# A decoder layer with 64 experts: four chunks routed later, the routing tables in pieces, the expert stage written out with weights in two transfers

**Trace summary.** One profiled execution on the slowest core, in us unless ns is written; L12 is line 12 of the kernel. 1 busy time (PEld: TensorE's weight loads), 2 busy tenths in 40 slices (PEclk: granted clock), 3 DMA queues, 4 the chain that ended last, 5 costly groups with the idle time before them and its releaser, 6 DMA issues.

```text
span 2257.5 us, 40979 instructions
## 1 busy us (share of the span) xinstructions
PE 1901.4 (84%) x9016; PEld 1275.8 (57%) x9017; DVE 1695.3 (75%) x3756; ACT 1185.1 (52%) x2140; POOL 1225.2 (54%) x905
## 2 busy tenths in 40 slices
PE   6994789898898989897998887998999989999600
PEld 2331446565555656566877754656777767777500
DVE  5796999998998999985699986114666655665488
ACT  3676678786776878774668652232333323333200
POOL 0000898787877878761127776564555544555400
PEclk9996799999999999998999989998999999999855
DMA  4344312212121221328962252224666667555487
GB/s 137 122 167 192 108 57 93 99 47 97 48 97 54 90 97 47 97 62 277 340 214 99 100 177 100 80 97 150 192 212 181 188 197 224 163 149 150 166 319 276
DMA packets 167589, 324.91 MB, mean 144 GB/s; under 512 B 21666, under 2 KB 112804, under 8 KB 156452
## 3 DMA queue, kind: packets, MB, share of 16 engines
q1 hardware_dynamic: 88260, 168.14, 23.1%
q10 hardware_dynamic: 51552, 78.65, 12.0%
q0 software_dynamic: 27648, 76.58, 9.2%
HBM read 173.61 MB, written 149.69 MB: 143 GB/s over the span
## 4 chain that ended last, share of the span: by engine, by line
PE 55%; DVE 21%; issue 9%; ACT 6%; DMA 5%; POOL 2%; ACTq 1%; DVEq 1%; SPq 0%; POOLq 0%
PE psum L1306 12%; DVE arena L1487 8%; PE psum L1318 7%; PE psum L1061 5%; PE psum L1028 5%; PE psum L1244 4%; PE psum L1299 3%; DMA arena<-d_outs 3%; PE psum L969 3%; DVE arena L1504 2%; PE psum L972 2%; ACT arena L726 2%; PE psum L1077 2%; PE psum L1257 2%; ACT psum L753 2%
## 5 line engine op out<-in xcount | busy, mean ns | idle before, releaser
L1487 DVE TENSOR_TENSOR_SCAN arena<-psum,arena 128x512 f32<-128x512 f32 x512 | 622.0, 1266 | 36.4 <-ACT psum L753 29.6
L598 POOL TENSOR_TENSOR arena<-arena 128x2048 f32<-128x2048 f32 x128 | 580.3, 4534 | 0.1
L636 POOL DMA_INDIRECT d_outs<-arena x320 | 306.8, 959 | 292.2 <-DVE arena L1822 193.9
L753 ACT ACTIVATE psum<-arena,a_neg 128x512 f32 (+1 forms) x512 | 350.4, 689 | 125.9 <-DVE arena L1487 122.3
L1028 PEld LDWEIGHTS psum<-s_ident,arena 128*128 128x128 f32 x2048 | 242.8, 145 | 302.8 <-ACT arena L726 114.5
L1061 PE MATMUL psum<-arena,s_ident 128*128 128x512 f32 x768 | 405.5, 611 | 0.0
L1028 PE MATMUL psum<-s_ident,arena 128*128 128x128 f32 x2048 | 312.3, 283 | 72.2 <-ACT arena L726 54.0
L1306 PE MATMUL psum<-arena 128*128 x1280 | 337.8, 387 | 12.1 <-DMA arena<-in_experts 10.3
L629 POOL DMA_INDIRECT d_rows<-arena,s_ct x256 | 249.5, 975 | 104.2 <-issue 77.7
L726 ACT ACTIVATE arena<-psum,s_ct 128x512 f32<-128x512 f32 x384 | 259.1, 675 | 49.1 <-PE psum L1028 36.1
L1813 DVE TENSOR_TENSOR arena<-arena,psum 128x128 f32<-128x128 f32 x320 | 92.2, 288 | 204.8 <-ACT arena L902 204.0
(11 more groups left out here) (210 smaller groups left out, 2790.2 us busy)
## 6 DMA issues: line engine op xcount, KB each, us to landing
d_rows<-arena SPq DMA_DIRECT2D x40, 1056.0 KB, 12.3
arena<-d_rows ACTq DMA_DIRECT2D x320, 132.0 KB
arena<-d_bc SPq DMA_DIRECT2D x128, 256.0 KB, 3.2
arena<-d_outs ACTq DMA_DIRECT2D x32, 1024.0 KB, 7.2
arena<-in_experts SPq DMA_DIRECT2D x64, 384.0 KB
arena<-d_delta SPq DMA_DIRECT2D x9, 1024.0 KB, 4.9
arena<-d_xc SPq DMA_DIRECT2D x9, 1024.0 KB, 7.8
arena<-d_sz SPq DMA_DIRECT2D x9, 1024.0 KB, 7.0
```

What stands on the lines that cost most here:

```text
L598: nc.gpsimd.tensor_tensor(c_dbx[:, n % 2, :].rearrange("p (g t) -> p g t", g=DG), c_u[:, c % 2, :].rearrange("p (g t) -> p g t", g=DG), b, ...
L636: pool.indirect_dma_start(d_outs, bass.IndirectOffsetOnAxis(ap=e_idx[b], axis=0), e_o[b], None).then_inc(e_st[b], 16)
L753: nc.scalar.activation(psum[:, DA + g % DA_BANKS, :], c_delta[:, c % 2, g * CHUNK:(g + 1) * CHUNK], ACT.Exp, scale=a_neg[:, g, n:n + 1]).t ...
L1487: nc.vector.tensor_tensor_scan(c_h[:, n % HSLOTS, g, :], psum[:, DA + g % DA_BANKS, :], c_dbx[:, n % 2, g * CHUNK:(g + 1) * CHUNK], c_carr ...
```

**Starting point.**

| what | value |
|---|---|
| time, median of 3 | 2261.68 us |
| the profiled execution: time, span | 2259.36 us, 2257.5 us |
| TensorE, VectorE, ScalarE, GpSimd busy | 84%, 75%, 52%, 54% of the span |
| granted TensorE clock, mean | 0.932 |
| TensorE busy, 1600 to 1700 us (expert stage) | 99.56 of 100 us |
| TensorE busy, 1800 to 1900 us (expert stage) | 89.39 of 100 us |
| TensorE waits for expert weights, in all | 10.3 us, 2 times |
| TensorE waits for VectorE's hidden product ahead of the shared down product | 11.0 us, 2 times |
| attention steps without routing: transposes of the probabilities (L1170) at | 1068.25, 1074.82, 1081.39, 1087.96 us |
| sends: indirect transfers of GpSimd (L629) start at | 1501.09, 1502.35, 1503.61 us |
| shared experts: first product in the chain, last wait for the sends ends | 1323.19 us, 1532.61 us |
| VectorE builds the tables (L1739 to L1747 in the chain) | 1397.98 to 1409.03 us |

**Task.**

```python
E, K = (64, 8); G, TG = (8, 4); H, HS = (128, 512)
def _route(xf, router_w, e_bias):
    scores = jax.nn.sigmoid(xf @ router_w.T)
    sb = scores + e_bias
    grp = jax.lax.top_k(sb.reshape(S, G, E // G), K // TG)[0].sum(-1)
    gidx = jax.lax.top_k(grp, TG)[1]                 # 4 of 8 groups
    ...
    topk_idx = jax.lax.top_k(masked, K)[1]           # 8 experts of those groups
    w = jnp.take_along_axis(scores, topk_idx, axis=1)
    w = w / (w.sum(-1, keepdims=True) + 1e-20)
    return (topk_idx, w)
# out[token] = shared(x) + sum over its 8 experts of w * down(silu(gate(x)) * up(x))
```

**Modification.**

- Routing parts from the turn (R_TURN) on come 4, 8, 11 and 14 steps later for the last four chunks; a send's step is chosen anew (14 up to step 33, then one per 7/4 steps, the last at step 63, before 15, then one per 2 steps, the last at 66).
- The tables are built in five pieces, a start and four parts, one per step, beginning the step after the last weights (step 60).
- The expert stage is written out for all 320 tiles on TensorE, ScalarE and VectorE; GpSimd's part stays a loop of 8 tiles.
- Each expert's weights come as two transfers of half the columns, each half with its own semaphore, at most one of each half under way.
- VectorE's wait for a scattered result is done once a tile instead of twice; the 3 steps that gather a tile's weights come every 3 tiles.

```diff
+AHEAD = 3
+        RING_PARTS = slice(0, 3 * D // 2), slice(3 * D // 2, 3 * D)
+        ld_ring = [sem(f"ld_ring{h}") for h in range(2)]
...
-        SENT = [i for i in range(R_SLOTS + 1, S_STEP) if i % QT != 2]
-        SENT += [S_STEP + 2 * n for n in range(TILES - len(SENT))]
-        STEPS = range(-2, SENT[-1] + 1)
+        LATE = (0, 0, 0, 0, 4, 8, 11, 14)
+        SENT = [i for i in range(R_SLOTS + 1, 22) if i % 4 != 2] + [i for i in range(22, S_STEP) if i % 3]
+        SENT += [S_STEP + 7 * n // 4 for n in range(TILES - len(SENT))]
+        STEPS = range(-2, S_STEP + CHUNKS * SG)
+        def step_of(r, offset):
+            return offset + r * QT + (LATE[r] if offset >= R_TURN else 0)
         def chunk_at(i, offset):
-            return (i - offset) // QT if (i - offset) % QT == 0 and 0 <= (i - offset) // QT < CHUNKS else None
+            for r in range(CHUNKS):
+                if step_of(r, offset) == i:
+                    return r
+            return None
+        def chunks_by(i, offset):
+            return sum(step_of(r, offset) <= i for r in range(CHUNKS))
...
             with sp.Fori(RING, EXPERTS) as e:
                 done = sp.value_load(r_endi[0:1, bass.ds(e - RING, 1)], min_val=0, max_val=SLOT_TILES)
-                wait_apart(sp, ld_ring, e * 16, ld_x[0], 2 * 16)
-                sp.wait_ge(e_dn_ok, done)
-                sp.dma_start(r_ring[:, e % RING, :], experts[e]).then_inc(ld_ring, 16)
+                for h, part in enumerate(RING_PARTS):
+                    wait_apart(sp, ld_ring[h], e * 16, ld_x[0], 2 * 16)
+                    if h == 0:
+                        sp.wait_ge(e_dn_ok, done)
+                    sp.dma_start(r_ring[:, e % RING, part], experts[e][:, part]).then_inc(ld_ring[h], 16)
...
+                wait_from_one(pe, r_read_ok, chunks_by(step_of(r, R_TURN), R_RANK))
...
-                pe.wait_ge(r_xnT_ok, min(r + 2, CHUNKS) * KD)
+                pe.wait_ge(r_xnT_ok, chunks_by(step_of(r, R_RANK) - 1, R_TURN) * KD)
...
-            def e_gate_up(it, t, eid):
-                pe.wait_ge(ld_ring, eid * 16 + 16)
-                pe.wait_ge(e_xT_ok, it * EB + t + 1)
+            def e_gate_up(t):
+                loaded = pe.to_reg(eid[t % 4] * 16 + 16)
+                for h in range(2):
+                    pe.wait_ge(ld_ring[h], loaded)
+                pe.wait_ge(e_xT_ok, t + 1)
...
-            hold(e_steps(0, eid))
-            with pe.Fori(1, LAST) as it:
-                hold(e_steps(it, in_hand()))
-            e_steps(LAST, in_hand())
+            eid = {}
+            for t in range(AHEAD):
+                eid[t % 4] = expert(t)
+            for t in range(-AHEAD, SLOT_TILES):
+                if in_range(t + 3, SLOT_TILES):
+                    e_turn(t + 3)
+                if in_range(t + 2, SLOT_TILES):
+                    e_gate_up(t + 2)
+                if t >= 0 and t + 3 < SLOT_TILES:
+                    eid[(t + 3) % 4] = expert(t + 3)
+                if in_range(t + 1, SLOT_TILES):
+                    e_turn_hidden(t + 1)
+                if t >= 0:
+                    e_down(t)
...
                         part(chunk_at(i, offset))
-                        if part == r_weights and chunk_at(i, offset) == CHUNKS - 1:
-                            r_tables()
+                k = i - step_of(CHUNKS - 1, R_WEIGHTS) - 1
+                if k == 0:
+                    r_table_start()
+                elif in_range(k - 1, 4):
+                    r_table_part(k - 1)
...
-            with dve.Fori(2, TILES + 1) as it:
-                e_steps(it, it - 1)
-            with dve.Fori(TILES + 1, LAST) as it:
-                e_steps(it)
-            e_steps(LAST)
-            e_out(LAST, EB - 1)
+            for t in range(-AHEAD, SLOT_TILES + 1):
+                for part, at in ((e_index, t + 3), (e_out, t - 1), (e_hidden, t + 2), (e_turned, t + 1)):
+                    if in_range(at, SLOT_TILES):
+                        part(at)
+                n = t - EB
+                if n >= 0 and n % 3 == 0 and n // 9 < TILES:
+                    (e_equal, e_weighted, e_gathered)[n // 3 % 3](n // 9)
```

More of the change, by code:

```diff
@@ L264, in decoder_layer @@
         at = ar.at
-        r_eid = ar.take(EID, parts=1).bitcast(I32)
-        r_row = ar.take((1 - ar.at) % 4 + EID, parts=1).bitcast(I32)[:, -EID:]
+        r_eid = ar.take(-ar.at % 4 + EID, parts=1).bitcast(I32)[:, -EID:]
+        r_row = ar.take(EID, parts=1).bitcast(I32)
         ar.at = at
@@ L319, in decoder_layer @@
         ar.at = m_mark
-        LAST = SLOT_TILES // EB - 1
+        RING_PARTS = slice(0, 3 * D // 2), slice(3 * D // 2, 3 * D)
         e_xs = [ar.take(ROW) for _ in range(EB)]
@@ L334, in decoder_layer @@
         g_rows = [ar.take(TOPK, D) for _ in range(GB)]
-        (ld_spare, ld_a, ld_s, ld_b, ld_r, ld_dn, ld_ring, zeroed, setup, ln_var, sqrt_done, shift_ok, v_step,
+        (ld_spare, ld_a, ld_s, ld_b, ld_r, ld_dn, zeroed, setup, ln_var, sqrt_done, shift_ok, v_step,
          a_xn_ok, a_tp_ok, a_xnT_ok, a_xz_ok, a_ev_ok, a_tap_ok, a_tail_ok, a_xc_ok, a_sp_ok, a_bc_ok, a_dr_ok,
@@ L347, in decoder_layer @@
          g_sum_ok, g_out) = (sem(n) for n in (
-            "ld_spare ld_a ld_s ld_b ld_r ld_dn ld_ring zeroed setup ln_var sqrt_done shift_ok v_step "
+            "ld_spare ld_a ld_s ld_b ld_r ld_dn zeroed setup ln_var sqrt_done shift_ok v_step "
             "a_xn_ok a_tp_ok a_xnT_ok a_xz_ok a_ev_ok a_tap_ok a_tail_ok a_xc_ok a_sp_ok a_bc_ok a_dr_ok "
@@ L544, in _ @@
             sp.wait_ge(x_res_ok, TILES)
-            sp.dma_start(r_ring[:, 0, :], experts[0]).then_inc(ld_ring, 16)
+            for h, part in enumerate(RING_PARTS):
+                sp.dma_start(r_ring[:, 0, part], experts[0][:, part]).then_inc(ld_ring[h], 16)
             with sp.Fori(1, RING) as e:
-                sp.wait_ge(ld_ring, e * 16)
-                sp.dma_start(r_ring[:, e, :], experts[e]).then_inc(ld_ring, 16)
+                for h, part in enumerate(RING_PARTS):
+                    sp.wait_ge(ld_ring[h], e * 16)
+                    sp.dma_start(r_ring[:, e, part], experts[e][:, part]).then_inc(ld_ring[h], 16)
             sp.wait_ge(r_eid_ok, 1)
@@ L876, in _, with e_places @@
             act.wait_ge(r_eid_ld, 2 * 16)
-            def e_places(it, t, count):
+            def e_places(t):
                 _, first = nc.values_load_multi_w_load_instructions(
-                    r_row[0:1, bass.ds(it * EB + t, count)], engines=(ACT_ENGINE,), min_val=0, max_val=SLOTS - P,
+                    r_row[0:1, t:t + 4], engines=(ACT_ENGINE,), min_val=0, max_val=SLOTS - P,
                     skip_runtime_bounds_check_because="r_tables keeps every entry between zero and SLOTS - P")
@@ L886, in e_load, with e_turn @@
                 act.dma_start(e_xs[t % EB], d_rows[bass.ds(first, P), :]).then_inc(e_ld[t % EB], 16)
[L888 to L893, removed]
+            def e_turn(t, first):
+                act.wait_ge(e_tp_ok, t + 1)
                 nc.scalar.copy(flat(e_xT[t % 2]), psum[:, t % 2, 0:D]).then_inc(e_xT_ok, 1)
-                if in_range(it * EB + t + EB, SLOT_TILES):
-                    act.wait_ge(e_ix_ok, it * EB + t + 1)
+                if first is not None:
+                    act.wait_ge(e_ix_ok, t + 1)
@@ L898, in e_turn, with e_gate @@
                     e_load(t + EB, first)
-            def e_gate(it, t):
-                act.wait_ge(e_gu_ok, it * EB + t + 1)
+            def e_gate(t):
+                act.wait_ge(e_gu_ok, t + 1)
                 nc.scalar.activation(e_sg[t % 2], psum[:, 2 + t % 2, 0:HID], ACT.Silu).then_inc(e_sg_ok, 1)
[L904 to L919, removed]
+            firsts = []
+            for t in range(0, EB, 4):
+                firsts += e_places(t)
+            for t in range(EB):
+                e_load(t, firsts[t])
+            firsts = firsts[EB:]
+            for t in range(-AHEAD, SLOT_TILES):
+                if in_range(t + AHEAD, SLOT_TILES):
+                    if (t + AHEAD) % 4 == 0 and t + AHEAD + EB < SLOT_TILES:
+                        firsts = e_places(t + AHEAD + EB)
+                    e_turn(t + AHEAD, firsts[(t + AHEAD) % 4] if t + AHEAD + EB < SLOT_TILES else None)
+                if in_range(t + 2, SLOT_TILES):
+                    e_gate(t + 2)
@@ L1290, in _, with expert, e_turn @@
             pe.wait_ge(d_res_ok, CHUNKS)
[L1292 to L1297, removed]
+            def expert(t):
+                return pe.value_load(r_eid[0:1, t:t + 1], min_val=0, max_val=EXPERTS - 1)
+            def e_turn(t):
+                pe.wait_ge(e_ld[t % EB], t // EB * 16 + 16)
                 for k in range(KD):
@@ L1300, in e_turn @@
                 ins.then_inc(e_tp_ok, 1)
-            def e_gate_up(it, t, eid):
-                pe.wait_ge(ld_ring, eid * 16 + 16)
-                pe.wait_ge(e_xT_ok, it * EB + t + 1)
+            def e_gate_up(t):
[3 more added lines that the diff above has]
+                pe.wait_ge(e_xT_ok, t + 1)
```

(68 more changed lines are left out.)

**Forecast.** TensorE was to pace the expert stage, VectorE attention with routing, and GpSimd's sends to end the stage behind it; 2261.7 - 49 + 5 - 3 - 8 - 20 = 2187 us, predicted as 2186, range 2155 to 2215.

**Effect.**

| | before | after |
|---|---|---|
| time, median | 2261.05 us (2258.82 to 2263.52, 4 runs) | 2210.09 us (2207.39 to 2212.87, 4 runs) |
| profiled execution, span | 2257.5 us | 2208.6 us |

The account below looks back on a forecast made before the run.

Parts of the forecast that it names:

- term of 20 us for the shared experts: Stage behind attention, ending on GpSimd's sends: re-placed sends and tables in pieces recover most of the slack, 20 us off.
- The turns: 49 us off, 5 given back: Expert stage: 38 passes each lose 1.29 us at the turn, 49 off; extra wait and register operation may return 5.
- The two weight transfers: 3 us off: Expert stage: two transfers in flight shrink TensorE's 10.3 us wait for weights, which faster tiles would grow; 3 us off.
- Attention: 8 us off: Attention stage, paced by VectorE where routing is mixed in: some four steps quicker by 2.1 us, 8 us off.
- The way to the other side: Expert stage: straight-line code fetched no faster than turns refetch, 49 us more; late routing returns 28: 2283 us; slower 0.05.

**Why the prediction held in its range, and which step failed.**

The main cause of the measured gain is the expert loop's turns, above all TensorE's. With the expert stage alone written out the kernel took 2224.1 us against 2260.9; with only TensorE's part written out, 2230.8. At a turn of the loop before, five groups of weight loads in a row came late, by 1.35 us in all, with no engine or transfer that released them, and each of 38 passes took about 14.3 us for eight tiles; written out, eight tiles take 13.02 us. The late routing, alone in the kernel before, brought 9 us more; the weights in two transfers up to 4.5.

The measured 2210.1 us lie 5 us below the upper end of the range, 2215. The whole term of 20 us for the shared experts stayed away; that the range still held is owed to its width and not to the sum.

Point by point:

- **The turns: 49 us off, 5 given back.** Right in mechanism and nearly in size. It said that each of 38 passes loses 1.29 us at its turn. The time that the gaps between tiles have above 1.63 us, long gaps of over 2.7 us left aside, fell from 45.9 to 4.1 us, 42 off against 44. With TensorE's part alone written out eight tiles take 13.4 us, so 0.9 us of a turn are TensorE's own and 0.4 come with the loops of ScalarE and VectorE, which the prediction did not tell apart. The 5 us for a second wait and a register operation per tile were not seen as such: the pitch of eight written-out tiles is 8 times 1.63.
- **The two weight transfers: 3 us off.** Missed in sign, though both effects that it named are there. TensorE's idle time for weights, 10.3 us before, was to grow with faster tiles and shrink with two transfers. It is 13.1 us with the expert stage alone written out and 10.9 in the changed kernel: the two nearly cancel. Two transfers refill faster, 2.8 us an expert against 3.3, but near 1820 us TensorE still outruns them. With the slow tiles behind the waits and one wait of 1.3 us for VectorE the gaps above 2.7 us grew from 13.3 to 17.5 us. Taking the two transfers back cost 4.5 us by the medians, within the spread of the runs.
- **Attention: 8 us off.** Right in direction, low by 4 us: it counted some four steps quicker by 2.1 us each. The attention stretch became 11.7 us shorter, 268.4 against 280.1, and takes 268.8 with the late routing alone in the old kernel. Of the 11.7 us 6.1 lie between the first and the last softmax maximum, and 5.6 behind that, up to the first shared product.
- **The shared experts: 20 us off. This is the step that failed.** It said that the last 28 us of this stretch were sends alone, with TensorE done. TensorE was not done: its last shared down product started at 1529.8 us, the last send at 1530.2. I had read the chain of waits as if what it leaves out stood idle; it follows one of several chains, and here two ended 1.2 us apart. Nor did the sends set the pace: the stage that it put at "about 213 us" against 182 us of sends takes 209.4 from the first shared product to the landing of the last send, and with half of the sends left out the stretch up to the first expert product still took 216.7 us against 217.6. The last send then started at 1528.7 us, since GpSimd waits for the rows of each step. The chain of that run goes through the shared products for 75% of the stretch, so these set it. What the tables in pieces gave back there (TensorE's wait ahead of the down products 11.0 to 3.4 us) the routed chunks took (their wait 2.5 to 10.1 us, and their work): 217.4 us after.
- **The way to the other side.** It feared that written-out code is fetched no faster than a loop turn refetches it. That would have shown as a stall every few tiles. There is none: most gaps in the stage are 1.6 us, and seven between 2 and 2.7 are left of 38. Its premise is not borne out either: the turns refetched nothing, as the next rows show.

The sum, 2187 us, missed the measured time by 23 us; the terms in the traces make about 25 of it: 20 for the shared experts, 7 for the long gaps and 2 for the turns, less 4 that attention gave more.

Whether the 0.9 us of TensorE's turn are the branch itself or the register moves that carry three experts' numbers over the turn was not separated; both went together. A fetch of instructions they are not, as far as the queues that carry instructions show it (packets, MB, share of time): first the kernel before, 1560 to 2100 us, some 37 turns; then the kernel with TensorE's part alone written out, 1580 to 2080 us.

```profile
q8 instruction: 1, 0.02, 0.0%
q14 instruction: 2, 0.02, 0.0%
```

```profile
q8 instruction: 30, 0.49, 0.4%
q14 instruction: 1, 0.01, 0.0%
```

From 1600 to 2100 us the kernel before has no such packet at all, and the weight loads come late at its turns there too (at 1615 us five groups by 1.41 us in all). It is the written-out code that fetches: queue q8 fills where TensorE's part alone is written out, with 16 KB about every 16 us, and the tiles show no stall for it.

The Trainium skill, page "Runtime: NRT & Kernel Launch", section "Instruction fetch mechanics", says that a taken branch to a target outside the fetched window stalls for a fetch, and that this is one reason why kernels prefer full unrolling where possible. The rows show no fetch at a turn, so the time lost here is not that stall.

**What to carry to other kernels.**

Where one engine has the whole of a stage and its loop body is a few microseconds, compare the pitch inside a pass with the pitch over the turn: 1.3 us on 13 was 2% of this kernel, and a peeled first pass shows what straight code would give. Before a chain of waits is read as "only this engine works here", look at the last start of the other engines' work in that stretch; two chains of equal length give nothing when one is cut. Whether a turn refetches its code can be read from the instruction queues, and needs no guess. A faster consumer needs its ring refilled faster as well, and work moved out of one stage has to find real slack in the next.

**What the runs showed of the hardware.**

A dry ring costs more than its idle time. In the windows of the changed kernel (us from and to: time, then busy time and count of PE, PEld, DVE, ACT and POOL, granted TensorE clock, DMA share, GB/s):

```profile
1810.00:1820.00 10.00, 8.97 (x49) 7.06 (x47) 5.79 (x24) 3.63 (x12) 5.76 (x6) 1.00 0.84 249
1820.00:1830.00 10.00, 3.30 (x9) 2.19 (x9) 1.81 (x7) 0.91 (x3) 1.45 (x2) 0.83 0.64 192
1830.00:1840.00 10.00, 6.86 (x22) 5.43 (x23) 2.23 (x9) 1.30 (x4) 1.43 (x2) 0.66 0.65 183
1840.00:1850.00 10.00, 10.00 (x57) 8.34 (x56) 6.31 (x25) 3.90 (x12) 5.47 (x6) 1.00 0.83 237
```

After two waits of 5 us the mean granted clock fell to 0.83 and 0.66, between its levels of 2.4 and 1.2 GHz, and the gate and up products of the tile behind the second wait took 2.07 us, where those of a tile at a granted clock of 1.00 take 1.03. Of the 17.5 us in large gaps 10.9 are idle time for weights and 1.8 belong to the one wait for VectorE; the other 4.8 lie in the tiles around the waits. The Trainium skill, page "TensorE: Matmul & The Clock Gate", section "What's actually happening", says that the array drops to 1.2 GHz when it has been idle and comes back with work; the rows agree.

The kernel before, with loops of 8 tiles on TensorE, ScalarE and VectorE, moved no instruction packet from 1600 to 2100 us; with the three written out 54 packets, 0.69 MB, came between 1560 and 2060 us, and TensorE kept its 1.63 us a tile but for the waits named.

GpSimd's scatters took 0.96 us each, one per 1.26 us when they stood back to back, and with half of them left out neither the attention stretch nor the shared experts' moved by more than 2.5 us: transfers by the hundred beside TensorE cost it nothing that these traces show beyond that.
